# Delta layer: second-chunk products in a row, and the block inversion between the taps of the fourth projection

**Profiler page.** The page is one execution under the profiler, slowest core; times in us unless marked ns, Lnnn a source line. Parts: engine busy times, 40 slices in busy tenths (PEclk is TensorE's granted clock), DMA queues, the critical chain, the costliest instruction groups (busy, mean ns, idle before and its releaser), DMA issues. The chain is left out here.

```text
span 1887.6 us, 29292 instructions
## 1 busy us (share of the span) xinstructions
PE 1736.4 (92%) x9804; PEld 1215.1 (64%) x9804; DVE 1246.2 (66%) x3267; ACT 1008.3 (53%) x2326; POOL 129.7 (7%) x121
## 2 busy tenths in 40 slices
PE   6899999999999999999999756999999899999897
PEld 3577667667776776776677644555554567767654
DVE  5788888888888888888888666222224544544535
ACT  5677777777777777777777344111112344444411
POOL 1001001100101010011001000000000000000000
PEclk8999999999999999999999777999999999999999
DMA  2101110110111011101101010223231100000010
GB/s 92 34 14 30 39 28 18 35 40 16 32 34 41 13 30 40 23 23 35 40 15 21 18 45 29 63 84 97 78 97 42 43 28 15 14 28 0 20 42 31
DMA packets 136436, 69.25 MB, mean 37 GB/s; under 512 B 110064, under 2 KB 118768, under 8 KB 136048
## 3 DMA queue, kind: packets, MB, share of 16 engines
q1 hardware_dynamic: 136304, 67.51, 13.8%
HBM read 60.06 MB, written 7.41 MB: 36 GB/s over the span
## 5 line engine op out<-in xcount | busy, mean ns | idle before, releaser
L454 PE MATMUL ps<-xT,w_in 128*128 128x512 f32 x512 | 232.0, 602 | 12.6 <-DMA w_in<-in_w_in 7.1
L1591 PE MATMUL ps<-xT,m_w 128*128 128x512 f32 x400 | 182.7, 600 | 1.1 <-PEq L110 1.1
L454 PEld LDWEIGHTS ps<-xT,w_in 128*128 128x128 f32 x512 | 95.2, 192 | 117.7 <-issue 110.0
L1005 DVE SCALAR_TENSOR_TENSOR conv<-raw,conv_cur,conv 128x1020 f32<-128x1020 f32 (+2 forms) x96 | 122.3, 1275 | 42.6 <-ACT conv L763 40.3
L1628 ACT ACTIVATE m_sg<-ps 128x512 f32<-128x512 f32 x50 | 29.9, 597 | 222.0 <-PE ps L1591 222.0
L1671 DVE TENSOR_TENSOR m_mid<-ps,m_weight 128x512 f32<-128x512 f32 x44 | 30.4, 691 | 165.4 <-PE ps L1591 165.4
L1591 PEld LDWEIGHTS ps<-xT,m_w 128*128 128x128 f32 x400 | 77.0, 193 | 77.2 <-issue 74.7
L482 PE MATMUL ps<-w_z,xT 128*128 128x256 f32 x512 | 123.6, 379 | 0.0
L1005 DVE SCALAR_TENSOR_TENSOR vT<-raw,conv_cur,vT 128x1020 f32<-128x1020 f32 (+2 forms) x96 | 122.1, 1272 | 1.7
L642 PE MATMUL ps<-w_out,E 128*128 128x256 f32 x512 | 116.9, 382 | 0.0
L1043 DVE SCALAR_TENSOR_TENSOR Bm<-ps,c_neg,E 128x128 f32<-128x128 f32 x256 | 77.5, 344 | 51.6 <-PE ps L529 45.2
(11 more groups left out here) (296 smaller groups left out, 3737.0 us busy)
## 6 DMA issues: line engine op xcount, KB each, us to landing
m_w<-in_m_w SPq DMA_DIRECT2D x25, 384.0 KB, 3.3
w_in<-in_w_in SPq DMA_DIRECT2D x16, 512.0 KB, 4.1
m_weight<-m_comb_rows SPq DMA_DIRECT2D x20, 256.0 KB, 4.4
x_w<-in_x_w SPq DMA_DIRECT2D x8, 640.0 KB, 3.9
w_z<-in_w_in SPq DMA_DIRECT2D x16, 256.0 KB, 3.1
w_out<-in_w_out SPq DMA_DIRECT2D x16, 256.0 KB, 3.0
d_blocks_out<-blk_uu SPq DMA_DIRECT2D x16, 256.0 KB, 2.0
f_raw<-in_f_w SPq DMA_DIRECT2D x8, 384.0 KB, 3.1
```

The costliest lines, as they stand in the source:

```text
L454: done = pe.matmul(ps[:, 2 * (ct % 2) + h, :], w_in[:, c, ct * P:(ct + 1) * P], k.xT[:, c, h * 512:(h + 1) * 512], start=c == 0, stop=c == ...
L1005: ins = dve.scalar_tensor_tensor(to, src, conv_cur[:, w:w + 1], to, ALU.mult, ALU.add)
L1591: done = pe.matmul(ps[:, 4 + 2 * half + m, :], w_gu[q][:, m, c, :], k.xT[:, c, half * HALF:(half + 1) * HALF], start=c == 0, stop=c == KT - 1)
```

**Starting point.**

| | before |
|---|---|
| median of 3 runs | 1887.32 us (1886.93 to 1888.26) |
| profiled execution, its time | 1889.43 us |
| its span | 1887.6 us |
| PE busy | 1736.4 us (92%) |
| DVE busy | 1246.2 us (66%) |
| ACT busy | 1008.3 us (53%) |
| one tap on vT, L1005 on DVE | mean 1272 ns, 96 of them |
| Bm, L1043 on DVE | 77.5 us busy, idle before it 51.6 us, of which 45.2 us on L529 (the second-chunk products) |
| block load `blk<-d_blocks_in`, L368 | issue to landing 2.4 us (median of 16) |

**Reference program.**

```python
mixed = silu(causal_depthwise_conv1d((x @ W_qkv).T, conv_w))      # 4 taps
q, k, v = split(mixed);  z = x @ W_z
decay = exp(cumsum differences), lower triangle
A = -(k_beta @ k.T * decay), strictly lower                       # per chunk
inv = I + A + A@A + ...                                           # unit lower triangular inverse
# per chunk, with the state passed on:
v_new = inv @ (v_beta - ...state...);  out = q @ state + (q @ k.T * decay) @ v_new
x += (rmsnorm(out * silu(z)) * norm_w) @ W_out
```

**Patch.**

`products` makes the four second-chunk products behind z's tiles 4 and 5, one after the other, where z's tiles 5, 6, 7 and 2 stood one ahead of each; z's tiles 6, 7, 2 and 3 follow them, and the callers make tiles 0 and 1 as before. In VectorE's turn the inversion of the blocks stands behind the first of the three taps of the fourth projection, no longer behind the third. The preparation of the first head keeps its taps together.

```diff
@@ products
-                project_z(t, B, peeled=peeled)
+                project_z(t, 4, 5, peeled=peeled)
                 for b in range(B):
-                    project_z(t, (5, 6, 7, 2)[b])
                     pe.wait_ge(bi0_ready, at + b)
                     pe.matmul(bank(b, 2 * P), kq[q][:, 2 * b + 1, 0, :], kq[q][:, 2 * b + 1, :, :], start=True, stop=True)\
                         .then_inc(kk1_ready, 1)
+                project_z(t, 6, 7, 2, 3)
@@ PE first
-                project_z(0, 3, 0, 1)
+                project_z(0, 0, 1)
@@ PE turn
-                    project_z(t + 1, 3, 0, 1)
+                    project_z(t + 1, 0, 1)
@@ DVE turn
                 normalise(t, q)
                 if more:
-                    taps(n, 3)
+                    tap(n, 3, 1)
                     invert_blocks(n)
+                    tap(n, 3, 2)
+                    tap(n, 3, 3)
                 add_out(t)
```

**Effect.** Slower: a run takes 4.4% more time than it did.

| | before | after |
|---|---|---|
| median | 1887.47 us (4 runs) | 1971.47 us (1969.25 to 1973.95, 4 runs) |
| ratio | | 1.0439 (95%: 1.0426 to 1.0452) |
| profiled execution, its time and span | 1889.43, 1887.6 us | 1971.40, 1969.6 us |
| PE busy | 1736.4 us (92%) | 1751.2 us (89%) |
| mean granted clock of TensorE | 0.973 | 0.956 |

What follows compares the result with a forecast made beforehand. TensorE was taken as the limit in the delta layer; 6.75 us of wait plus 2.3 us of clock minus 1.3 us back made 7.75 us in each of 15 turns, 116 us, so 2003 us, range 1968 to 2025.

Steps and rivals of the forecast that it cites:

- the direction: Whole kernel: the change makes it slower, chance 0.94; faster 0.04, within 0.2% 0.02.
- Three terms: Each delta-layer turn: 6.75 us later transposes of v, 2.3 us for slower clock, 1.3 us back from waits on the inverse.
- the multiplication by 15: Delta layer: a net loss of 7.75 us a turn was taken for all 15 turns, giving 116 us.
- The wait for the late taps: TensorE ahead of the transposes of v: it goes on near 463.0 instead of 456.25, +6.75 us, after about 7.5 us idle.
- The lower clock: Transposes of v behind the wait: some 4.4 us at half speed, granted clock 0.50, cost about 2.3 us each turn.
- What is given back: TensorE each turn: 0.78 us wait ahead of the output's transposes goes; the 0.82 us wait for the inverse and followers shrink 1.3 us.
- 7.75 us in each of 15 turns: Delta layer: net loss per turn, 6.75 + 2.3 - 1.3 us, charged alike to every turn, 116 us in all.
- The prediction's sum without the clock's part: Delta layer, 15 turns: the loss if the half-speed clock cost nothing, 82 us instead of 116 us.
- The 66.07 us taken for a turn: Delta layer: time of one head pair, 448.76 to 514.83 between two equal points, with TensorE idle under 3 us of it.

**Why the direction and the range held, and where the sum was too large.**

**The main cause.** The inversion of the blocks, 7.4 us on VectorE, was put ahead of the last two taps of the fourth projection. Those taps and the Silu behind them release TensorE's transposes of v, and in the kernel before that Silu ended only 0.8 us ahead of them (455.42 and 456.25). With the inversion between the taps TensorE stands for 7 us in each of 15 turns: 105 us of wait at that place in the trace, where there was none in the turns before. The two halves run alone show it: with only the inversion moved the kernel took 2024.54 us, with only the products regrouped 1862.24 us, against 1885.54 us for the kernel before, run beside them.

The direction was right, and the measured 1971.47 us lies only 3 us above the lower end of the range of 1968 to 2025. Three terms were of the right kind; the multiplication by 15 failed.

**The wait for the late taps: right, a little too long.** The prediction put the transposes of v 15.0 us behind the transposes of the output (7.49 + 0.78 + 6.75). They came 14.2 us behind, from 7.49 before, 0.8 us less in each turn than forecast. Most of that is the block load, which landed 2.98 us behind the transposes of the output, where 3.5 had been reckoned.

**The lower clock: right, and a little too dear.** The prediction charged 2.3 us a turn, from a place in the first turn where the same transposes followed a 6.25 us wait at a granted clock of 0.50. After the change the clock was 0.50 again behind each of the 15 waits, the lower of its two levels (1.2 and 2.4 GHz), and the transposes took 3.67 us in most turns instead of 1.91. The Trainium skill, TensorE: Matmul & The Clock Gate, in the section "HAM oscillation — how this bites in real kernels", describes a kernel whose wait in every tile makes each tile start at the throttled clock again, so that the cost is paid once a tile; here the trace agrees, with 0.50 behind the wait and slow transposes in every turn that waits. From the first transpose of v to the next turn's first projection it took 5.45 us on the mean after the change, and 3.48 us before in the turns without a wait ahead of that projection: 1.97 us a turn, where 2.3 had been charged. In the turn whose transposes start at 494.27 us the clock was back 3.7 us later; the 4.4 us reckoned were those of the first turn.

That this is a cost of its own was tried with 7 unused matmuls put into each wait, so that the wait kept its length and the clock did not fall in it: the kernel took 1953.02 us instead of 1971.47. The loop makes two turns a pass. Turns in which it does not jump back gained 2.4 us on the mean; of the six in which it does, three lost 2.1 to 2.2 us to another wait, ahead of the first projection, and a lower clock behind that one, so the 18 us are a net gain.

**What is given back: 2.1 us a turn as summed, partly by other ways.** The prediction counted 0.78 us for TensorE's wait ahead of the output's transposes and 1.3 us for its waits on the inverse (UT). From the transposes of v to the next turn's output transposes it took 57.56 us on the mean before and 57.42 us after, though the clock costs 1.97 us of it: some 2.1 us are given back. The 0.78 us went as forecast, and the products with z behind them take 0.16 us less. The solve of the head takes 0.7 us less; its waits on UT fell from 11.1 to 3.9 us between 200 and 1000 us, some 0.55 us a turn and less than half of the forecast. The remaining 0.46 us are the waits of TensorE ahead of the first projection where the loop jumps back (4.3 and 1.1 us between 200 and 1000 us), which the slowed transposes hide and the prediction had not seen. With the products alone regrouped a turn took 63.54 us, 1.50 less than before, and the waits on UT stayed at 10.3 us; with the inversion alone moved they fell to 3.0 us. The terms of a turn are then 6.7 + 1.97 - 2.1 = 6.6 us.

**The step that failed: "7.75 us in each of 15 turns".** A turn grew by 71.60 - 65.04 = 6.56 us, and only the 14 intervals between one turn's output and the next grew so: +91.9 us. The fifteenth case is the head solved in the last turn. That turn has no projections to cover the way of the inverse through DRAM, and in the kernel before TensorE waited 7.28 us there for UT and 1.80 us for U's second half, and worked behind these waits at a granted clock of 0.50. With the inversion earlier and TensorE later both waits were gone, and from the transposes of v to the last turn's output transposes it took 40.25 us instead of 52.21. So this stretch, counted as 7.75 us more, became 1093.64 - 1033.96 = 59.68 to 1179.06 - 1124.55 = 54.51 us, 5.2 us less. That wait stood in the trace of before and did not enter the sum. The start of the layer gave 1.3 us and the layers behind 3.4 us: 91.9 - 5.2 - 1.3 - 3.4 = 82.0, the difference of the two spans.

Between the 116 us forecast and these 82 lie 34 us: the last turn is 13 of them, the smaller growth of the 14 turns 17 (14 x 1.19; 0.8 of the 1.19 is the shorter wait and 0.3 the clock), and the rest the start and the end. The prediction's sum without the clock's part, 82 us, comes out at the measured size by chance: the clock did cost 1.97 us a turn, and the last turn, the shorter wait, the start and the end made up for it. The 66.07 us taken for a turn was that of one turn in two; they alternate between 64.2 to 64.9 and 65.1 to 66.2.

**What to carry to other kernels.**

Moving a long step ahead of a short one in an engine's program is paid by whoever waits for the short one, here 7 us of TensorE in each turn: name the next reader of each result that is held back, and see what that reader's engine still has to do. Two changes made together can carry opposite signs, here -23 and +139 us alone and +84 together, which is not their sum, so run each alone. Before a cost per turn is multiplied by the number of turns, look at the first and the last turn: here the last one lacked the projections that hid 9 us of waiting for the inverse in the others.

**What was not expected of the hardware.**

Where the loop jumps back, at the start of every second turn, TensorE stood ahead of the first projection: 0.76 to 1.14 us in the six such turns before, and 0.73 to 2.58 us with 7 matmuls put into each wait for v. In the turns between it did not. After the change, with the transposes ahead of it slowed, the trace shows no wait there. The profile puts part of it down to v's copies and part to no releaser.

The traces show one more thing at these places. In the kernel before, the kernel after and the one with the 7 matmuls, each of the six jumps has a load of a block of instructions (queue q8) between the start of the transposes of v and the first projection, and the turns between two jumps have none there. The load took 0.9 to 1.4 us, and the first projection began 1.6 to 2.2 us after it had landed. In the three turns with waits of 2.25 to 2.58 us two blocks were loaded side by side, one of them for about 2 us, and the first projection followed 1.9 to 2.5 us behind. So the loading of instructions, rather than v's copies, may be what holds TensorE there; no run tried it.
